# Relative-position bias terms of an attention kernel computed on four 32-key column tiles of TensorE instead of two 64-key ones

## The chip, the core and the metric

The kernel runs as one program on one core of a Trainium2 chip. The metric is the device time of one execution in microseconds (us); three executions were timed, and one more was recorded by the hardware profiler. The profile names the engines PE (TensorE's matmuls), PEld (TensorE's weight loads), DVE (VectorE), ACT (ScalarE), POOL (GpSimd) and SP (SyncE).

## The reference, cut to what matters

The program is a decoder layer of three parts: self-attention over 1024 rows with 16 heads of 8 dimensions and a relative-position term, cross-attention to a masked context, and a quantised feed-forward part, each followed by a layer norm. The change touches the first part alone:

```
qkv = q @ in_proj_weight.T + in_proj_bias
...
scores = jnp.einsum('bhid,bhjd->bhij', qh, kh)
pos = jnp.arange(l)
rel = jnp.clip(pos[None, :] - pos[:, None], -K, K) + K
bias_r = jnp.einsum('bhid,rd->bhir', qh, rel_pe)
bias = jnp.take_along_axis(bias_r, jnp.broadcast_to(rel[None, None], (b, h, l, l)), axis=-1)
attn = jax.nn.softmax(scores + bias, axis=-1)
out = jnp.einsum('bhij,bhjd->bhid', attn, v)
```

With K = 64 the bias depends on the distance only where query and key are less than 64 rows apart; farther away it is one of two values per query.

## The kernel before, in words

Self-attention runs in 8 stages: 4 groups of 4 heads (`hg`), each with 2 chunks of 512 queries (`c`). A stage has 8 tiles, one for each 128 keys (`J`). A tile's scores stand transposed, keys on partitions and 4 x 512 queries on columns, in four PSUM banks. TensorE writes them in three kinds of matmul: `far` (line 1679) and `near` (line 1676), bf16 with 120 contraction rows and 128 keys wide, which also carry the far bias and a guard through extra rows; and `bias` (line 1671), f32, which adds the distance-dependent term for blocks of 16 queries near the tile. A bias matmul contracts 16 queries x 8 dimensions = 128 rows, has 64 columns (4 heads x 16 queries) and is 64 keys wide: half `w` of the key tile goes to column tile `w` of the array. A fully near tile has 12 query blocks for each half; `score_plan` lists the halves' blocks in turn. Of the 8 tiles of a stage 4 have 12 steps of such blocks (in two of these, one half has only 8), one has 4, three have none: 736 bias matmuls in all 8 stages. An f32 matmul stands in the records as two passes, so there are 1472 records.

ScalarE takes each bank through Exp into `probs` (line 940). The `value` matmuls (line 1708) then multiply by `v_ext`: f32, 32 wide, the four heads on the four 32-wide column tiles of the array, 512 columns per head and tile in one to three pieces. They run one tile late, between the last two score slots of the next tile: in a tile with bias, right behind the bias matmuls.

Between them TensorE does side jobs for the next stage: `max` (line 1552, 512 columns, VectorE reduces the result at line 1189), `bias` (line 1561, 129 columns), `query` (line 1568) and `rows` (transposes, line 1574). Three PSUM banks serve them; a job waits until its bank was emptied three jobs ago. `timetable()` decides ahead, with the NS_ constants as costs, before which main matmul each job stands. Where a job falls into a run of bias or value matmuls (`IN_TILES`), it is issued as two 64-wide matmuls instead of one 128-wide; the planner charges `NS_TURN` for a change between 128-wide and narrower work, and nothing for one between 64 and 32:

```
if tiled != m[0]:
    pe += NS_TURN
    tiled = m[0]
```

`main_plan` marks both bias and value matmuls as tiled (`m[0]`).

Of the kernel before, what the change touches and what calls it, by code (L numbers as in the profile page):

```python
# [38 lines left out]
P = 128  # L39
# [4 lines left out]
KREL = 64  # L44
NREL = 2 * KREL + 1
G = 4
NG = H // G
NPART = 3
HALF = P // 2
NH = S // HALF  # L50
CROWS = NPART * NH
CPITCH = 64
KROWS = CROWS + NPART * NPART * D
KW = S + NREL
B16 = P // D
# [29 lines left out]
def score_plan(J, c):  # L85


    lo, hi = near_range(J, c)
    plan = []
    blocks = (hi - lo) // B16  # L90
    for t0 in range(0, blocks, 8):
        n = min(8, blocks - t0)
        pos = t0 * G * B16
        for g in range(G):
            plan.append((pos // 512, pos % 512, "near", g, lo + t0 * B16, n))
    pos = (hi - lo) * G
    for g in range(G):
        for a, b in ((c * CHUNK, lo), (hi, (c + 1) * CHUNK)):
            i = a
            while i < b:  # L100
                n = min(b - i, 512 - pos % 512)
                plan.append((pos // 512, pos % 512, "far", g, i, n))
                i += n
                pos += n

    halves = [range(max(lo, P * J + w * HALF - KREL), min(hi, P * J + (w + 1) * HALF + KREL), B16) for w in range(2)]
    for pair in zip_longest(*halves):
        for w, i in enumerate(pair):
            if i is not None:
                pos = (i - lo) * G  # L110
                plan.append((pos // 512, pos % 512, "bias", w, i, 1))
    return plan
# [139 lines left out]


NS_COLUMN = 0.4167
NS_BIAS = 67.0
NS_LEAST = 56.0
NS_TURN = 92.0
NS_THROUGH = 225.0
# [105 lines left out]
def build(nc, t):  # L364
# [8 lines left out]
    with ctx:  # L373
# [64 lines left out]
        pe_win = sbs("pe_win", [P, WIN], F32)  # L438
# [249 lines left out]
        TURNS, VALUES_IN, READY_CHUNKS, IN_TILES = timetable()  # L688
# [824 lines left out]
        def _(pe):  # L1513

            pe.wait_ge(ld_proj, 80)
            for w in range(2):
                for c in range(2):
                    mm = pe.matmul(ps[:, 2 * w + c, :], wT[:, w * E:(w + 1) * E], xT[:, c * 512:(c + 1) * 512], start=True, stop=True)  # L1518
# [3 lines left out]
            for J in range(NT):  # L1522
                out = ps[:, 4 + J // 4, (J % 4) * P:(J % 4 + 1) * P]
                pe.matmul(out, xT[:, J * P:(J + 1) * P], wT[:, 2 * E:3 * E], start=True, stop=False)
                mm = pe.matmul(out, ones_row[:, :], bv[:, :], start=False, stop=True)
# [52 lines left out]
            for k, (kind, u, c) in enumerate(first_plan()):  # L1578
                if k % FIRST_QUERY_STEP == FIRST_QUERY_STEP - 1 and k // FIRST_QUERY_STEP < QUERY_JOBS:
                    n = k // FIRST_QUERY_STEP  # L1580
# [15 lines left out]
            def side_jobs():  # L1596

                for k, (kind, s, u, c) in enumerate(JOBS):
                    hg = s // 2
                    if (kind, u) == ("bias", 0) and hg > 0:  # L1600
                        pe.wait_ge(rows_in, hg)
                    if kind == "rows" and u == 0:
                        pe.wait_ge(r_step, (s + 1) * R_STEPS)
                    if k >= len(SIDE):
                        taken, count = EMPTIED[k - len(SIDE)]
                        other = wide_ready if JOBS[k - len(SIDE)][0] == "query" else side_taken
                        pe.wait_ge(other if taken else side_used, count)
                    n = HALF if IN_TILES[k] else P
                    if kind == "max":
                        mm = max_job(side_bank(k), hg, u, c, n)  # L1610
                    elif kind == "bias":
                        mm = bias_job(side_bank(k), hg, u, n)
                    elif kind == "query":
                        mm = query_job(side_bank(k), hg, u, s % 2, n)
                    else:
                        mm = rows_job(side_bank(k), s % 2, u)
                    mm.then_inc(side_ready, 1)
                    yield
# [26 lines left out]
            def score_slot(T, s):  # L1645


                stage, J = T // NT, T % NT
# [3 lines left out]
                for at, (chunk, col, kind, g, i, n) in enumerate(ops):  # L1652
                    number = T * NCH + order.index(chunk)
                    dst = ps[:, SCORE_BANKS[number % len(SCORE_BANKS)], :]
# [3 lines left out]
                    if s == 0 and at == 0 and stage > 0 and J == 0:  # L1658

                        k = job_place("rows", stage)  # L1660
# [4 lines left out]
                    if kind == "bias":  # L1665
                        if J == first_near(stage % 2):

                            pe.wait_ge(wide_used, (stage + 1) * QUERY_JOBS)
                        x = (P * J - i) + (WIN - P - KREL)
                        rows = slice(g * HALF, (g + 1) * HALF)  # L1670
                        mm = pe.matmul(dst[rows, col:col + G * B16], pe_win[:, x + g * HALF:x + (g + 1) * HALF],  # L1671
                                       q_blk[:, i // B16 * G * B16:(i // B16 + 1) * G * B16],
                                       start=False, stop=True, skip_group_check=True)
                    elif kind == "near":
                        out = dst[:, col:col + n * G * B16].rearrange("p (a g b) -> p a g b", g=G, b=B16)[:, :, g, :]
                        mm = pe.matmul(out, kr(hg, g, J * P, P), qr(hg, g, i, n * B16).rearrange("p (a b) -> p a b", b=B16),  # L1676
                                       start=first, stop=True, skip_group_check=True)
                    else:
                        mm = pe.matmul(dst[:, col:col + n], kr(hg, g, J * P, P), qr(hg, g, i, n),  # L1679
                                       start=first, stop=True, skip_group_check=True)  # L1680
# [326 lines left out]
```

## Time and profile before

| what | value |
|---|---|
| three timed runs | 511.66, 513.92, 514.13 us; median 513.92 |
| the profiled execution: its own time | 513.2 us |
| the profiled execution: span of the instructions | 511.3 us |
| mean granted TensorE clock over the span | 0.878 |
| attention stages within the span | about 61.6 to 322.6 us |

The span leaves out 1.9 us of start and end. The profiled execution is 0.7 us faster than the median of the timed runs. A busy share counts an engine's instructions from start to end; matmuls overlap each other, so their spacing is read from starts.

### The profile page before, as it was taken

The page shows a single profiled execution, that of the slowest core. Times are in us where ns is not written, and L with a number is a line of the kernel's source. Part 1 is how long each engine was busy: PE and PEld are TensorE (multiplying, and loading weights), DVE is VectorE, ACT ScalarE, POOL GpSimd, SP SyncE. Part 2 cuts the span into 40 slices and gives each one's busy share as a digit, 9 for nine tenths or more (in the row PEclk, how much of TensorE's full clock was granted, in tenths as well). Part 3 has the DMA queues.
Part 4 walks back from the last instruction along what each step waited for, and adds up shares of the span by engine and source line. Part 5 has one row for each costly group of instructions (what it writes and reads, how often), then busy time and mean ns, then how long its engine had stood idle before and what let it go on. Part 6 is the DMA issues. An engine that isn't in the chain of part 4 may idle for free.

```text
span 511.3 us, 11138 instructions
## 1 busy us (share of the span) xinstructions
PE 430.5 (84%) x4427; PEld 240.2 (47%) x4428; DVE 355.4 (70%) x748; ACT 259.2 (51%) x460; POOL 113.1 (22%) x115
## 2 busy tenths in 40 slices
PE   5547499999999999999999999658999999952461
PEld 2311275357673466743776558546333433412231
DVE  1849789788987889877899150254456766759794
ACT  1401145865457754569545884102876766721332
POOL 3233133031130321303213000025005344311001
PEclk9657599999999999999999999757899999985555
DMA  5597820000000000000000000000000000000001
GB/s 127 145 202 179 195 86 3 2 2 3 2 3 1 3 3 1 3 1 1 2 3 3 1 1 3 1 1 1 8 1 2 14 8 8 15 1 1 0 0 41
DMA packets 10986, 13.75 MB, mean 27 GB/s; under 512 B 4892, under 2 KB 8573, under 8 KB 10365
## 3 DMA queue, kind: packets, MB, share of 16 engines
q1 hardware_dynamic: 10941, 13.11, 10.9%
q8 instruction: 33, 0.54, 0.5%
q14 instruction: 12, 0.10, 0.1%
HBM read 10.91 MB, written 2.20 MB: 26 GB/s over the span
## 4 chain that ended last, share of the span: by engine, by line
PE 75%; DVE 13%; issue 5%; POOL 2%; ACT 2%; DMA 1%; POOLq 0%; SPq 0%; DVEq 0%; ACTq 0%
PE ps L1708 13%; PE ps L1552 11%; PE ps L1671 11%; PE ps L1679 9%; PE ps L1795 7%; PE ps L1805 6%; PE ps L1676 3%; DVE half_max L1163 2%; PE ps L1561 2%; PE ps L1568 2%; DVE x_den_rec L1438 1%; PE ps L1518 1%; PE ps L1764 1%; POOL q_rows L782 1%; PE ps L1639 1%
## 5 line engine op out<-in xcount | busy, mean ns | idle before, releaser
L940 ACT ACTIVATE probs<-ps 128x512 f32<-128x512 f32 x256 | 138.0, 599 | 84.6 <-PE ps L1679 44.3
L1189 DVE TENSOR_REDUCE half_max<-ps 128x1 f32<-128x512 f32 x224 | 140.0, 682 | 16.2 <-PE ps L1552 15.0
L1552 PE MATMUL ps<-k_rows,q_rows 120*64 120x512 bf16 (+1 forms) x350 | 95.5, 405 | 3.2 <-DVE half_max L1163 3.0
L838 POOL TENSOR_TENSOR q_blk<-q_wide,dmask 128x512 f32<-128x512 f32 x32 | 40.8, 1275 | 173.0 <-ACT q_wide L922 156.1
L1671 PE MATMUL ps<-q_blk,pe_win 128*64 128x64 f32 x1472 | 74.4, 225 | 0.0
L1671 PEld LDWEIGHTS ps<-q_blk,pe_win 128*64 128x64 f32 x1472 | 67.3, 138 | 10.4 <-issue 2.5
L1708 PE MATMUL ps<-probs,v_ext 128*32 128x192 f32 (+3 forms) x960 | 72.2, 402 | 0.0
L1679 PE MATMUL ps<-q_rows,k_rows 120*128 120x64 bf16 (+7 forms) x376 | 65.5, 280 | 0.0
L1384 DVE TENSOR_TENSOR p_sum<-p_sum,xp 128x2048 f32<-128x2048 f32 x19 | 44.1, 2321 | 16.5 <-ACT xp L988 16.5
L1552 PEld LDWEIGHTS ps<-k_rows,q_rows 120*64 120x64 bf16 (+1 forms) x350 | 27.6, 106 | 36.9 <-DVE half_max L1189 15.7
L1679 PEld LDWEIGHTS ps<-q_rows,k_rows 120*128 120x128 bf16 x376 | 30.7, 100 | 26.7 <-ACT probs L940 12.4
L988 ACT ACTIVATE xp<-ps,tile_bias,rn_ctx 128x512 f32<-128x512 f32 x48 | 33.4, 777 | 14.6 <-PE ps L1795 14.3
L1170 DVE TENSOR_REDUCE bias_max<-ps 128x2 f32<-128x258 f32 x64 | 26.6, 420 | 13.6 <-PE ps L1561 13.1
L1561 PE MATMUL ps<-k_rows,q_rows 120*64 120x129 bf16 (+1 forms) x172 | 18.5, 232 | 13.6 <-issue 11.2
L1708 PEld LDWEIGHTS ps<-probs,v_ext 128*32 128x32 f32 x960 | 20.6, 108 | 18.1 <-issue 7.7
L988 ACT ACTIVATE xp<-ps,x_bias,rn_key 128x512 f32<-128x512 f32 x32 | 22.4, 781 | 10.7 <-PE ps L1795 10.7
L1795 PE MATMUL ps<-q_lat,kT_ctx 64*128 64x512 f32 x96 | 23.8, 615 | 0.5 <-issue 0.5
L1676 PE MATMUL ps<-q_rows,k_rows 120*128 120x128 bf16 (+1 forms) x288 | 24.1, 212 | 0.0
L1805 PE MATMUL ps<-xp,v_ctx 128*64 128x512 f32 x96 | 22.6, 602 | 0.0
L922 ACT ACTIVATE q_wide<-ps 128x512 f32<-128x512 f32 x28 | 16.8, 601 | 11.1 <-PE ps L1568 11.0
L1676 PEld LDWEIGHTS ps<-q_rows,k_rows 120*128 120x128 bf16 x288 | 19.8, 101 | 5.0 <-issue 0.6
L1561 PEld LDWEIGHTS ps<-k_rows,q_rows 120*64 120x64 bf16 (+1 forms) x172 | 10.2, 107 | 23.6 <-issue 13.5
(194 smaller groups left out, 515.4 us busy)
## 6 DMA issues: line engine op xcount, KB each, us to landing
k_rows<-k_parts_d SPq DMA_DIRECT2D x12, 216.2 KB
q_rows<-q_parts_d SPq DMA_DIRECT2D x4, 576.0 KB
k_rows<-in_onehot_dram SPq DMA_DIRECT2D x4, 432.4 KB
k_parts_d<-k_part SPq DMA_DIRECT2D x3, 288.2 KB, 3.1
cx<-in_ctx_dram SPq DMA_DIRECT2D x18, 48.0 KB, 1.8
q_parts_d<-q_part SPq DMA_DIRECT2D x3, 256.0 KB, 3.0
w_ffn<-in_w_ffn_dram SPq DMA_DIRECT2D x1, 768.0 KB, 5.2
xT<-in_xT_dram SPq DMA_DIRECT2D x1, 512.0 KB
```

The source lines that it names most:

```text
L838: pool.tensor_tensor(dst, src, mask, ALU.mult).then_inc(wide_used, 1)
L940: act.activation(probs[:, T % NBUF, c * 512:(c + 1) * 512], ps[:, SCORE_BANKS[n % len(SCORE_BANKS)], :], ACT.Exp).then_inc(scores_used, 1)
L988: ins = act.activation(xp[:, par, at:at + 512], psf[:, at:at + 512], ACT.Exp, bias=bias, scale=scale[:, h:h + 1])
L1189: dve.tensor_reduce(half_max[:, u, c:c + 1], src, AX.X, ALU.max).then_inc(side_used, 1)
L1384: dve.tensor_tensor(p_sum[:, :], p_sum[:, :], xp[:, par, :], ALU.add).then_inc(x_sums, 1)
L1552: mm = pe.matmul(out[a:a + n, :], qr(hg, u // NT, u % NT * P + a, n), kr(hg, u // NT, c * 512, 512), start=True, stop=True)
L1671: mm = pe.matmul(dst[rows, col:col + G * B16], pe_win[:, x + g * HALF:x + (g + 1) * HALF], q_blk[:, i // B16 * G * B16:(i // B16 + 1) * G ...
L1676: mm = pe.matmul(out, kr(hg, g, J * P, P), qr(hg, g, i, n * B16).rearrange("p (a b) -> p a b", b=B16), start=first, stop=True, skip_group_ ...
L1679: mm = pe.matmul(dst[:, col:col + n], kr(hg, g, J * P, P), qr(hg, g, i, n), start=first, stop=True, skip_group_check=True)
L1708: mm = pe.matmul(out, v_ext[:, hg % 2, J, g, :], rhs, start=(J == 0 and x == 0), stop=True, skip_group_check=True)
L1795: mm = pe.matmul(ps[:, 2 * c + h, :], keys[h * XD:(h + 1) * XD, :], q_lat[h * XD:(h + 1) * XD, c * 512:(c + 1) * 512], start=True, stop=True)
L1805: mm = pe.matmul(ps[h * XD:(h + 1) * XD, OB + c, :], vals[:, h * XD:(h + 1) * XD], xp[:, par, c * S + h * 512:c * S + (h + 1) * 512], star ...
```

## The change

Each bias matmul of 64 keys becomes two of 32 keys, on column tiles 0 to 3; the query blocks that are covered stay those of the half. Side jobs in tiled runs become four 32-wide matmuls instead of two 64-wide ones. The planner's cost of one bias matmul goes from 67 to 30 ns, and the plan of the side jobs is computed anew.

```
+QUARTER = 32
...
-    halves = [range(max(lo, P * J + w * HALF - KREL), min(hi, P * J + (w + 1) * HALF + KREL), B16) for w in range(2)]
-    for pair in zip_longest(*halves):
+    quarters = [range(max(lo, P * J + w // 2 * HALF - KREL), min(hi, P * J + (w // 2 + 1) * HALF + KREL), B16)
+                for w in range(P // QUARTER)]
+    for pair in zip_longest(*quarters):
...
-NS_BIAS = 67.0
+NS_BIAS = 30.0
...
-                    n = HALF if IN_TILES[k] else P
+                    n = QUARTER if IN_TILES[k] else P
...
-                        rows = slice(g * HALF, (g + 1) * HALF)
-                        mm = pe.matmul(dst[rows, col:col + G * B16], pe_win[:, x + g * HALF:x + (g + 1) * HALF],
+                        rows = slice(g * QUARTER, (g + 1) * QUARTER)
+                        mm = pe.matmul(dst[rows, col:col + G * B16], pe_win[:, x + g * QUARTER:x + (g + 1) * QUARTER],
```

The lines behind `QUARTER` move down by one or two: bias 1671 becomes 1673, value 1708 becomes 1710, `max` 1552 becomes 1554.

On TensorE, the run of bias matmuls of the third tile of the first stage and the value pieces of the tile before it stand so before (a row is a line, `out<-in`, the tile's width x columns, and how many follow each other):

```order
L1671 MATMUL ps<-q_blk,pe_win 64x64 x4
L1561 MATMUL ps<-k_rows,q_rows 64x129 x4
L1671 MATMUL ps<-q_blk,pe_win 64x64 x8
L1561 MATMUL ps<-k_rows,q_rows 64x129 x4
L1552 MATMUL ps<-k_rows,q_rows 64x512 x4
L1671 MATMUL ps<-q_blk,pe_win 64x64 x5
L1552 MATMUL ps<-k_rows,q_rows 64x512 x2
L1671 MATMUL ps<-q_blk,pe_win 64x64 x6
L1552 MATMUL ps<-k_rows,q_rows 64x512 x2
L1671 MATMUL ps<-q_blk,pe_win 64x64
L1708 MATMUL ps<-probs,v_ext 32x256 x4
```

and so in the changed kernel:

```order
L1673 MATMUL ps<-q_blk,pe_win 32x64 x9
L1563 MATMUL ps<-k_rows,q_rows 32x129 x8
L1673 MATMUL ps<-q_blk,pe_win 32x64 x16
L1563 MATMUL ps<-k_rows,q_rows 32x129 x8
L1554 MATMUL ps<-k_rows,q_rows 32x512 x4
L1673 MATMUL ps<-q_blk,pe_win 32x64 x2
L1554 MATMUL ps<-k_rows,q_rows 32x512 x4
L1673 MATMUL ps<-q_blk,pe_win 32x64 x8
L1554 MATMUL ps<-k_rows,q_rows 32x512 x4
L1673 MATMUL ps<-q_blk,pe_win 32x64 x13
L1710 MATMUL ps<-probs,v_ext 32x256 x4
```

The run holds twice the matmuls at half the width, and its last bias matmul and the first value matmul now have the same width.

On TensorE, the end of the bias run of the fourth tile of the first stage, with the value pieces behind it and the side jobs between these, stands so before:

```order
L1671 MATMUL ps<-q_blk,pe_win 64x64 x4
L1708 MATMUL ps<-probs,v_ext 32x256 x4
L1552 MATMUL ps<-k_rows,q_rows 64x512 x2
L1708 MATMUL ps<-probs,v_ext 32x192 x4
L1552 MATMUL ps<-k_rows,q_rows 64x512 x2
L1708 MATMUL ps<-probs,v_ext 32x64 x4
L1679 MATMUL ps<-q_rows,k_rows 128x192
```

and so in the changed kernel:

```order
L1673 MATMUL ps<-q_blk,pe_win 32x64 x5
L1710 MATMUL ps<-probs,v_ext 32x256 x4
L1554 MATMUL ps<-k_rows,q_rows 32x512 x4
L1710 MATMUL ps<-probs,v_ext 32x192 x4
L1554 MATMUL ps<-k_rows,q_rows 32x512 x4
L1710 MATMUL ps<-probs,v_ext 32x64 x4
L1681 MATMUL ps<-q_rows,k_rows 128x192
```

The jobs stand at the same places; the width, which changed five times between the bias run and the value pieces' end before, does not change there any more.

Over the whole order between the first score and the last value matmul, the width changes 208 times before: 64 to 32 at 56 places, 32 to 64 at 17, and between 128 and a narrower width at 135. In the changed kernel it changes 133 times, all between 128 and 32. Side jobs in narrow runs are 94 `max`, 22 `bias` and 10 `query` jobs before, and 98, 19 and 8 after.

## Rows read from the trace of the kernel before

**Rows 1.** The page's first part: busy us, share of the span, instructions of each engine.

```profile
PE 430.5 (84%) x4427; PEld 240.2 (47%) x4428; DVE 355.4 (70%) x748; ACT 259.2 (51%) x460; POOL 113.1 (22%) x115
```

**Rows 2.** Windows: stretch, its us, busy us of each engine, granted clock, DMA.

```profile
61.60:322.60 261.00, 260.71 (x3709) 159.03 (x3706) 197.26 (x426) 160.70 (x298) 53.54 (x53) 0.99 0.03 8
90.00:270.00 180.00, 179.71 (x2482) 105.73 (x2474) 152.18 (x331) 112.32 (x209) 38.84 (x39) 1.00 0.01 2
```

**Rows 3.** Groups of PE by line and form: count, busy us, mean ns, idle before.

```profile
L1671 PE MATMUL ps<-q_blk,pe_win 128*64 128x64 f32 x1472 | 74.4, 225 | 0.0
...
L1708 PE MATMUL ps<-probs,v_ext 128*32 128x512 f32 x192 | 25.6, 605 | 0.0
...
L1708 PE MATMUL ps<-probs,v_ext 128*32 128x64 f32 x192 | 7.4, 226 | 0.0
```

**Rows 4.** The chain that ended last: start us, us, what, with its count.

```profile
178.50 0.66 PE ps L1552 x6
...
299.60 1.00 PE ps L1708 x8
...
302.18 0.61 PE ps L1671 x8
...
304.78 1.55 PE ps L1671 x40
...
309.21 1.55 PE ps L1671 x48
...
315.53 1.01 PE ps L1708 x24
```

**Rows 5.** Timeline of PE in three narrow stretches: start us, us, what, count.

```profile
304.51 0.27 PE L1679 MATMUL ps<-q_rows,k_rows 120*128 120x256 bf16 x1
304.71 0.28 PE L1671 MATMUL ps<-q_blk,pe_win 128*64 128x64 f32 x2
...
306.11 0.22 PE L1671 MATMUL ps<-q_blk,pe_win 128*64 128x64 f32 x1
306.26 0.26 PE L1708 MATMUL ps<-probs,v_ext 128*32 128x64 f32 x4
...
306.79 0.54 PE L1708 MATMUL ps<-probs,v_ext 128*32 128x448 f32 x1
307.26 0.20 PE L1679 MATMUL ps<-q_rows,k_rows 120*128 120x64 bf16 x1
```

**Rows 6.** Timeline of PE from 83.2 us, value pieces with side jobs between.

```profile
83.32 0.64 PE L1708 MATMUL ps<-probs,v_ext 128*32 128x256 f32 x8
83.89 0.41 PE L1552 MATMUL ps<-k_rows,q_rows 120*64 120x512 bf16 x2
84.22 0.53 PE L1708 MATMUL ps<-probs,v_ext 128*32 128x192 f32 x8
84.69 0.41 PE L1552 MATMUL ps<-k_rows,q_rows 120*64 120x512 bf16 x2
85.03 0.32 PE L1708 MATMUL ps<-probs,v_ext 128*32 128x64 f32 x8
85.28 0.26 PE L1679 MATMUL ps<-q_rows,k_rows 120*128 120x192 bf16 x1
```

**Rows 7.** Timeline of PE from 278.6 us, a bias run behind a 64-wide job.

```profile
278.61 1.45 PE L1671 MATMUL ps<-q_blk,pe_win 128*64 128x64 f32 x44
```

**Rows 8.** Timeline of PEld at 122.9 us: weight loads of successive value passes.

```profile
122.91 0.18 PEld L1708 LDWEIGHTS ps<-probs,v_ext 128*32 128x32 f32 x7
...
122.97 0.13 PEld L1708 LDWEIGHTS ps<-probs,v_ext 128*32 128x32 f32 x4
```

**Rows 9.** The side jobs' wait in PE's sequencer, and PE's timeline around its last one.

```profile
L1607 PEldq EVENT_SEMAPHORE  x10: 51/51/51, 90.6 to 282.0; - x10
...
281.99 0.91 PE L1671 MATMUL ps<-q_blk,pe_win 128*64 128x64 f32 x22
282.83 0.62 PE L1574 MATMUL ps<-identb,r_part 128*128 128x128 bf16 x8
```

## The prediction, made before the change was run

> **What bounds the kernel now.** Start with the busy shares [rows 1]: TensorE 84%, VectorE 70%, ScalarE 51%. A mean over the span hides stages, so go to the windows [rows 2]. In the attention stages TensorE is busy 260.71 of 261.00 us at a granted clock of 0.99, and between 90 and 270 us, where all engines work in step, VectorE is busy 152.18 of 180 us (85%) and ScalarE 112.32 (62%). The clock there is 1.00, the higher of its two levels, so no time can come from it. What TensorE saves in these 261 us comes off the end, unless VectorE or ScalarE cannot follow.
>
> "Busy" does not say that TensorE streams columns all the time, because matmuls overlap. For that, look at starts. Three narrow stretches [rows 5] show two neighbours of different width each. A 128-wide matmul of 256 bf16 columns starts at 304.51, the first 64-wide one 0.20 us later; three jobs of 512 bf16 columns take 0.66 us [rows 4], 0.43 ns a column, so its 256 are 0.11, and 0.09 are left. A 64-wide bias pass starts at 306.11, the first 32-wide value pass 0.15 later; a pass of bias takes 0.058 (below), 0.09 are left. A value pass of 448 columns starts at 306.79, the next 128-wide matmul at 307.26; at 0.846 ns a column (below) it takes 0.38, again 0.09. So each change of width costs about 0.095 us in which the array does nothing, also the change from 64 to 32. Over the attention stages 208 such changes are 20 us.
>
> **A bias pass, two tiles wide.** The run of 44 records [rows 7] follows a job of its own width, so no change stands in it. 44 records two abreast are 22 passes; from the first start to the last there are 21 intervals in 1.45 - 0.225 us (the mean duration, [rows 3]), so 58.3 ns a pass, 117 ns for a step of two passes. A full run of 24 passes takes 1.55 us on the chain until the value pieces come through [rows 4]: 24 x 58.3 ns is 1.40, and 0.15 is fixed. The short run (8 records, 4 lone blocks, 8 passes) takes 0.61: 0.47 and 0.14 fixed. The fixed part is the change to 32 (0.095) and about 0.05 of first weight loads that nothing covers. The run of 40 records also takes 1.55: in 4 of its 12 steps one tile works alone, and the step is no shorter. The time is therefore set by the steps, not by the number of instructions; the change keeps the 12 steps.
>
> **A pass, four tiles wide.** The trace has this very shape: value matmuls are f32, 128 contraction rows, 32 wide, four abreast, and some have 64 columns. Mean durations of 605 ns for 512 columns and 226 for 64 [rows 3] give 0.846 ns a column, 54 ns for 64. A tile's value work of 1024 column-passes takes 1.00 us in 2 passes (8 records) and 1.01 in 6 (24 records) [rows 4]: four more passes cost 0.01, 2.5 ns each. So 54 + 2.5 = 56.5 ns. The weight loads of two successive passes start at 122.91 and 122.97 [rows 8], which agrees to the rounding. I take 56.5 ns; the bounds are 54, the columns alone, and 58.3, today's pass.
>
> **The sum.** In 8 stages there are 32 runs of 24 passes and 8 runs of 8.
> - Full run: 24 x 56.5 ns + 0.03 for the first 32-wide loads (half of 0.05, rounded up) = 1.39 instead of 1.55; and the value pieces behind it lose their own uncovered first load of about 0.03 (1.00 us is 0.866 of columns, 0.095 of change, 0.03 to 0.04 rest). 0.16 + 0.03 = 0.19, x 32 = 6.1 us.
> - Short run: 8 x 56.5 ns + 0.03 = 0.48 instead of 0.61, and 0.03: 0.16 x 8 = 1.3 us.
> - Side jobs between value pieces, at 17 places. In [rows 6] the stretch from 83.32 to 85.28 is 1.96 us: columns 0.87, two jobs of 0.22 (three of them take 0.66, [rows 4]) 0.44, and 0.65 for five changes with their loads, 0.13 each. Four of the five go, two per job: 0.26 x 17 = 4.4 us.
> - Side jobs inside bias runs: 0.22 each before [rows 4], and four 32-wide matmuls stream the same 512 columns at the same time, so nothing. Twice as many instructions are covered by the array's streaming as long as they arrive in time (first rival). The new plan moves jobs by a few matmuls and has two changes to 128 fewer (0.2, left out).
> - Against it: jobs come 4 to 5% closer together in time, so some will find VectorE or ScalarE not done. Below: nothing. Above: all that is saved (second rival). VectorE was idle in 15% of the time [rows 2], so I take 1.5 us, nearer the lower end.
>
> 6.1 + 1.3 + 4.4 - 1.5 = 10.3 us. The profiled execution took 513.2 us, 0.7 less than the median of the timed runs: 502.9 there, about **503.5 us** against 513.9 (2.0% less). About 0.5% (2.6 us) is what a measurement of this kernel can tell from no change.
>
> **Rivals.**
>
> *Instructions do not arrive in time (slower).* A full run has 24 passes x 4 tiles x (load and matmul) = 192 instructions instead of 96. The densest steady pace in the trace is 88 instructions in 1.225 us [rows 7], 13.9 ns each. How far ahead the sequencer works is seen at 282.0: it is at the wait of a side job while the first of the 22 bias passes that stand before that job begins [rows 9], some 40 instructions ahead. The other 152 must be supplied during the run. The sign turns where they cost the 1.39 us plus the 10.3 / 32 = 0.32 that all else saves per run: 1.71 / 152 = 11.3 ns an instruction. Were 13.9 ns the limit, a run would take 2.11 us, 0.72 more, x 32 = 23 us: 526.5 us. For it: nothing denser is seen for longer than some 20 instructions. Against it: with a tile alone the pace is half and the step takes as long, so 13.9 is not a limit but what two tiles ask for; and the weight loads and matmuls of a value pass of four tiles, 8 instructions, follow each other within 0.06 us [rows 8]. Chance 0.13.
>
> The Trainium skill, page "TensorE: Matmul & The Clock Gate", section "Wait — 56ns, not 53.3ns?", speaks for this rival: starts of matmuls never come closer than about 25 ns. By it a step of 8 passes would take 200 ns instead of 117; over 416 steps that is an estimated 35 us more, near 540 us in all. This case's trace disagrees for matmuls on different column tiles: four value matmuls are begun within 0.02 us (their row lasts 0.26 with a mean of about 0.24 for one, [rows 3, 5]).
>
> *Supply limits in part.* Between 9.1 and 11.3 ns an instruction the run gets longer than 1.39 but not by all that is saved: 504 to 513, say 508. Chance 0.06.
>
> *VectorE becomes the bound (no change).* Of a stage of 32.6 us (261 / 8) it works 27.6. After the change a stage is 31.3, and the share 88%. If the order of jobs leaves it no more room than now, the seven stages with side jobs give all back and only the last, without them, gains 4 x 0.19 + 0.16 = 0.9 us: 513 us. For it: 85% is high for an engine fed in a fixed order. Against: TensorE has 0.0 us idle before bias and value matmuls [rows 3], so nothing is waited for there now. Chance 0.05.
>
> *Width is not what costs (the change does not do what it is priced for).* If going from f32 bias to f32 value or to bf16 jobs costs 0.095 us whatever the width, only passes and loads gain: 832 passes x 1.8 ns and 40 x 0.02, 2.3 us, 511.5. Against it: three 64-wide bf16 jobs stand within an f32 run of 64 at 0.22 us each [rows 4], just their columns. Chance 0.04.
>
> **Chances and range.** Forecast 0.72; the rest as above. Faster by over 0.5%: forecast and partial supply, 0.78 and some of the last rival's, 0.80. Slower by over 0.5%: 0.13. Within 0.5%: 0.07. The forecast's own range is 500 (no waits, 54 ns a pass) to 508 (three times the waits, 58.3 ns). To leave out no more than 2 in 10 it has to reach over the cases of no change but not over the slower one: 499.5 to 513.
>
> **What the profile after would show.** Bias line: 2944 records; a run of 96 records takes 1.36 to 1.42 us on the chain, with value pieces starting one pass (0.06) behind the last bias pass instead of 0.15. Value work behind a bias run: 0.97 instead of 1.00, with the change to 128 after it. The stretch of [rows 6]: about 1.44 instead of 1.96. VectorE's busy share in the middle stages: 88%. Granted clock: still 1.00. Wrong would be: bias passes of 80 ns or more late in a run but dense at its start (supply); weight loads of side jobs that wait for VectorE's reduce by several us more in total; or a gap of 0.15 left between bias and value (width).

## The result, and the profile after

Four runs of the changed kernel gave 494.71 to 499.22 us, median **495.1 us**; four of the kernel before, on the same chip, 511.66 to 514.13, median 512.88. The ratio is 0.967, 95% interval 0.963 to 0.971. The prediction said 2.0% less and 499.5 to 513 us; it is 3.3% less, outside that range. The direction was right, the size was not.

The profiled executions took 513.2 us (before) and 495.1 us (after), 18.1 us apart. Three marks on TensorE split them: the first score matmul, the last value matmul, the end of the span.

| stretch of the span, us | before | after | difference |
|---|---|---|---|
| up to the first score matmul | 61.38 | 60.22 | -1.2 |
| attention, first score to last value matmul | 260.23 | 247.76 | -12.5 |
| behind the last value matmul | 189.73 | 185.25 | -4.5 |

The prediction had -10.3 for attention and nothing for the other two rows. The page's first part for the changed kernel (busy us, share of the span, instructions), against [rows 1]:

```profile
PE 413.3 (84%) x6183; PEld 236.9 (48%) x6184; DVE 354.0 (72%) x748; ACT 258.9 (52%) x460; POOL 113.3 (23%) x115
```

TensorE's share did not move: it lost 17 us of busy time in a span that lost 18. Its instructions grew by 1756, 1472 of them bias records. The windows show where it stays the bound; of before, all of attention, with busy us per engine, granted clock, DMA share and GB/s:

```profile
61.38:321.61 260.23, 259.94 (x3706) 158.72 (x3704) 197.48 (x428) 160.70 (x298) 53.54 (x53) 0.99 0.03 8
```

and of after, all of attention and the middle stages that [rows 2] show of before:

```profile
60.22:307.98 247.76, 247.30 (x5466) 157.99 (x5464) 196.47 (x430) 160.56 (x298) 53.76 (x53) 0.99 0.03 10
90.00:270.00 180.00, 179.54 (x4004) 113.58 (x4008) 160.66 (x351) 115.66 (x214) 43.57 (x44) 1.00 0.01 3
```

In the middle stages VectorE is now busy 160.66 of 180 us (89%, predicted 88%) and TensorE still 179.54, so TensorE keeps its place as the bound; the clock is 1.00 there, the higher of its two levels, as before. The bias line as a group (count, busy us, mean ns, idle before):

```profile
L1673 PE MATMUL ps<-q_blk,pe_win 128*32 128x64 f32 x2944 | 72.2, 220 | 0.0
```

Twice the records of [rows 3] in 72.2 us instead of 74.4: a record is no shorter (220 ns, 225 before), but four now run side by side. The chain in two full bias runs with the value work behind each, and then at the end of attention (start us, us, what):

```profile
295.33 1.48 PE ps L1673 x96
296.81 0.86 PE ps L1710 x16
297.67 0.19 PE ps L1681
...
299.90 1.48 PE ps L1673 x96
301.37 0.87 PE ps L1710 x24
302.24 0.14 PE ps L1681
...
305.98 0.87 PE ps L1710 x20
306.84 0.58 PE ps L1641 x4
...
307.45 0.47 DVE den_rec L1254
...
309.45 0.61 DVE o_grp L1236
...
310.20 1.96 PE ps L1737 x16
```

A full run and the value work behind it take 2.34 us, from 295.33 to 297.67 and again from 299.90 to 302.24. In [rows 4] the same pair is 1.55 + 1.00 = 2.55. The chain cuts the pair at another point than before, so only the sum compares.

TensorE's timeline shows the cut itself in the first of these runs and two other places (start us, us, what, count):

```profile
80.84 0.41 PE L1710 MATMUL ps<-probs,v_ext 128*32 128x256 f32 x3
80.89 0.22 PE L1673 MATMUL ps<-q_blk,pe_win 128*32 128x64 f32 x1
80.95 0.59 PE L1710 MATMUL ps<-probs,v_ext 128*32 128x256 f32 x5
81.28 0.48 PE L1554 MATMUL ps<-k_rows,q_rows 120*32 120x512 bf16 x4
81.50 0.59 PE L1710 MATMUL ps<-probs,v_ext 128*32 128x192 f32 x8
81.83 0.48 PE L1554 MATMUL ps<-k_rows,q_rows 120*32 120x512 bf16 x4
82.05 0.38 PE L1710 MATMUL ps<-probs,v_ext 128*32 128x64 f32 x8
82.36 0.26 PE L1681 MATMUL ps<-q_rows,k_rows 120*128 120x192 bf16 x1
...
83.99 0.58 PE L1673 MATMUL ps<-q_blk,pe_win 128*32 128x64 f32 x14
84.36 0.36 PE L1710 MATMUL ps<-probs,v_ext 128*32 128x192 f32 x2
84.41 0.23 PE L1673 MATMUL ps<-q_blk,pe_win 128*32 128x64 f32 x2
84.46 1.03 PE L1710 MATMUL ps<-probs,v_ext 128*32 128x192 f32 x14
85.43 0.82 PE L1681 MATMUL ps<-q_rows,k_rows 120*128 120x512 bf16 x3
...
295.26 1.55 PE L1673 MATMUL ps<-q_blk,pe_win 128*32 128x64 f32 x96
296.63 1.05 PE L1710 MATMUL ps<-probs,v_ext 128*32 128x192 f32 x16
297.61 0.26 PE L1681 MATMUL ps<-q_rows,k_rows 120*128 120x192 bf16 x1
```

The full run goes from 295.26 to 296.63, 1.37 us for 24 passes, and the value pieces follow without a gap. The short run with its value work lasts from 83.99 to 85.43, 1.44 us. Before it took 0.61 + 0.99 = 1.60 on the chain, the first of them in [rows 4] and the second right behind it:

```profile
302.79 0.99 PE ps L1708 x8
```

The stretch that answers to [rows 6], two jobs between value pieces, lasts from 80.84 to 82.36, 1.52 us instead of 1.96; each job now adds 0.22 (81.28 to 81.50), just its columns.

The end of attention differs in a way that the prediction had not looked at. On the chain of before it reads:

```profile
320.17 1.87 PE ps L1708 x40
322.04 0.58 PE ps L1639 x4
...
322.64 0.47 DVE den_rec L1252
...
324.65 0.61 DVE o_grp L1234
...
325.39 3.62 PE ps L1735 x16
```

L1639 transposes a normalised output tile; VectorE then divides (`den_rec`, `o_nat`) and writes `o_grp`, without which L1735 cannot start. Before, its last two matmuls (four records) stand behind the last value piece. In the changed kernel the same matmuls (L1641) stand ahead of the last tile's two value pieces, and VectorE works while TensorE does those. From the last value matmul's start to L1735 it was 3.78 us (321.61 to 325.39); to L1737 it is now 2.22 (307.98 to 310.20). The order of the two kernels on TensorE, before:

```
L1708 MATMUL ps<-probs,v_ext 32x64 x4
L1708 MATMUL ps<-probs,v_ext 32x192 x4
L1708 MATMUL ps<-probs,v_ext 32x320 x4
L1639 MATMUL ps<-sel_nat,o_grp 128x36 x2
L1735 MATMUL ps<-sel_nat,o_grp 128x36 x8
```

and in the changed kernel:

```
L1710 MATMUL ps<-probs,v_ext 32x64 x4
L1641 MATMUL ps<-sel_nat,o_grp 128x36 x2
L1710 MATMUL ps<-probs,v_ext 32x192 x4
L1710 MATMUL ps<-probs,v_ext 32x320 x4
L1737 MATMUL ps<-sel_nat,o_grp 128x36 x8
```

The rest is TensorE's clock. Windows of the 40 us behind the last value matmul (busy us of PE, PEld, DVE, ACT and POOL, then the granted clock), of before:

```profile
321.61:361.61 40.00, 28.48 (x116) 20.43 (x110) 16.93 (x54) 7.87 (x14) 9.71 (x7) 0.63 0.00 1
```

and of after:

```profile
307.98:347.98 40.00, 29.47 (x130) 19.11 (x124) 17.90 (x55) 11.75 (x22) 9.71 (x7) 0.74 0.01 3
```

TensorE has little to do there and waits often; the clock goes between its two levels, 2.4 and 1.2 GHz (1.00 and 0.50), and was longer at the lower one before. Of the 4.5 us, 1.56 are the earlier start of L1737 and the other 2.9 the clock: piece by piece the two chains of the 42 us behind attention differ only in TensorE's pieces, 1.66 us of it in the 16 records of L1735 and L1737 (3.62 against 1.96).

### The profile page after: what moved, and what is told of

It reads as the page before. It is cut to its first block, busy times and chain, and to the rows that moved or that the text cites. A ratio compares the mean times of both kernels' runs of the same rounds, so it can differ in the third digit from the quotient of the medians.

```text
span 493.2 us, 14650 instructions
## 1 busy us (share of the span) xinstructions
PE 413.3 (84%) x6183; PEld 236.9 (48%) x6184; DVE 354.0 (72%) x748; ACT 258.9 (52%) x460; POOL 113.3 (23%) x115
## 4 chain that ended last, share of the span: by engine, by line
PE 74%; DVE 14%; issue 5%; POOL 2%; ACT 2%; DMA 1%; POOLq 0%; SPq 0%; DVEq 0%; ACTq 0%
PE ps L1710 12%; PE ps L1554 12%; PE ps L1673 10%; PE ps L1681 9%; PE ps L1797 7%; PE ps L1807 6%; PE ps L1678 3%; DVE half_max L1165 2%; PE ps L1563 2%; PE ps L1570 1%; DVE x_den_rec L1440 1%; POOL q_rows L784 1%; PE ps L1520 1%; PE ps L1641 1%; PE ps L1766 1%
## 5 line engine op out<-in xcount | busy, mean ns | idle before, releaser
L1554 PE MATMUL ps<-k_rows,q_rows 120*32 120x512 bf16 (+1 forms) x550 | 99.1, 394 | 3.2 <-DVE half_max L1165 3.0
L1710 PE MATMUL ps<-probs,v_ext 128*32 128x192 f32 (+3 forms) x960 | 76.1, 397 | 0.0
L1673 PE MATMUL ps<-q_blk,pe_win 128*32 128x64 f32 x2944 | 72.2, 220 | 0.0
L1673 PEld LDWEIGHTS ps<-q_blk,pe_win 128*32 128x32 f32 x2944 | 63.4, 110 | 9.8 <-issue 2.7
L1554 PEld LDWEIGHTS ps<-k_rows,q_rows 120*32 120x32 bf16 (+1 forms) x550 | 28.7, 97 | 30.3 <-DVE half_max L1191 10.3
L1172 DVE TENSOR_REDUCE bias_max<-ps 128x2 f32<-128x258 f32 x64 | 26.7, 421 | 12.2 <-PE ps L1563 11.3
L1710 PEld LDWEIGHTS ps<-probs,v_ext 128*32 128x32 f32 x960 | 29.1, 109 | 10.9 <-issue 4.2
L1563 PE MATMUL ps<-k_rows,q_rows 120*32 120x129 bf16 (+1 forms) x242 | 18.8, 227 | 12.9 <-issue 10.4
L1563 PEld LDWEIGHTS ps<-k_rows,q_rows 120*32 120x32 bf16 (+1 forms) x242 | 10.4, 99 | 23.8 <-issue 12.5
```

Source lines behind the costliest of these rows:

```text
L1554: mm = pe.matmul(out[a:a + n, :], qr(hg, u // NT, u % NT * P + a, n), kr(hg, u // NT, c * 512, 512), start=True, stop=True)
L1710: mm = pe.matmul(out, v_ext[:, hg % 2, J, g, :], rhs, start=(J == 0 and x == 0), stop=True, skip_group_check=True)
```

## The experiments

The theory: attention lost its time to the change of widths as predicted, and the stretch behind it got shorter because the new plan puts the last transposing matmuls ahead of the last value pieces. The rivals: the new plan itself also removed waits in attention; or the stretch behind attention differs by chance, with the clock. In the tables "attention" and "behind" are the two lower rows of the table above, from each kernel's profile.

**The order at the end of attention, in both kernels.** `timetable()` issues a transposing matmul when their share done falls behind the share of main matmuls done times 1.05. In the kernel before, this factor alone was raised:

```
-                late = (k - len(side)) / len(nat) < (i - nat_from) / (len(main) - nat_from) * 1.05
+                late = (k - len(side)) / len(nat) < (i - nat_from) / (len(main) - nat_from) * 1.15
```

> The kernel before, with one factor of the planner changed so that the last two of the 48 recorded passes' worth of o_grp transposing jobs (two matmuls, line 1639) stand before the last value pieces and not behind them, as in the changed kernel; widths are untouched. Theory 1 (the changed kernel's plan, not its widths, shortened the part behind attention by taking these two matmuls off the end): the stretch from the last value matmul to the start of line 1735 goes from 3.8 to about 2.2 us, 1.6 us less in all; if TensorE's clock then also falls later, up to 3.2 less: ratio 0.994 to 0.997, attention itself unchanged at 260.2 us from first score to last value. Theory 2 (the part behind attention got shorter by the clock's chance alone): ratio 0.999 to 1.001 beyond the scatter of either kernel.

In the changed kernel it was lowered, so that two transposing matmuls end behind the value pieces again:

```
-                late = (k - len(side)) / len(nat) < (i - nat_from) / (len(main) - nat_from) * 1.05
+                late = (k - len(side)) / len(nat) < (i - nat_from) / (len(main) - nat_from) * 0.9
```

> The changed kernel, with the same factor lowered so that two of these matmuls stand behind the last value pieces, as they did before the change. Theory 1: 1.6 to 3.2 us slower than the changed kernel, about 497 to 498 us, with attention unchanged at 247.8 us. Theory 2: as the changed kernel, 495.

The changed kernel was run once more, unchanged, beside them:

> The changed kernel once more, for the scatter of the parts outside attention. All theories: 494 to 499 us; attention (first score to last value) 247.8 us within 0.3. What differs between executions is the stretch before the first score (60.2 us in the changed kernel's profile, 61.4 in that of before) and the one behind the last value (185.3 against 189.7), each by 1 to 3 us with the granted clock. If the two stretches repeat to 0.3 us, the clock's chance is no explanation.

And it was run with the planner's cost of a bias matmul at half the old 67 ns, so that two 32-wide ones cost the planner what one 64-wide one did; widths and matmuls are those of the change:

```
-NS_BIAS = 30.0
+NS_BIAS = 33.5
```

> The changed kernel with the planner's cost of a bias matmul at 33.5 ns, so that a bias run costs in the plan what it cost before (24 x 67 = 48 x 33.5) and the side jobs stand nearly where they stood; width changes 135 instead of 133; the two last transposing matmuls are behind the last value pieces. Theory 1 (widths and passes give the attention's gain, the plan gives only the end): attention 247.8 to 248.5 us, all in all 1.6 to 3.2 us slower than the changed kernel, 497 to 498. Rival (the new plan gives a good part of the attention's gain, by fewer waits): attention 250 us or more, in all above 499.

These four shared 11 runs of the kernel before (median 513.03):

| kernel | median us (range, runs) | ratio to before, interval | attention | behind |
|---|---|---|---|---|
| before, last transposing matmuls earlier | 507.35 (505.82 to 510.29, 6) | 0.989, 0.987 to 0.992 | 260.74 | 186.13 |
| after, last transposing matmuls later | 498.98 (498.04 to 499.28, 5) | 0.973, 0.971 to 0.975 | 247.54 | 188.27 |
| after, unchanged | 495.64 (495.00 to 499.01, 6) | 0.968, 0.966 to 0.971 | 247.99 | 185.33 |
| after, planner's cost 33.5 | 501.36 (500.64 to 503.40, 4) | 0.978, 0.975 to 0.981 | 250.92 | 188.25 |

Moving them forward in the kernel before takes 5.7 us off its median, and moving them back in the changed one adds 3.3 us; attention stays within 0.5 us in both. Both are a little more than expected. In the first the matmuls moved further than in the changed kernel: L1735 starts 1.34 us behind the last value matmul, 2.44 earlier than before, so 3.3 of the 5.7 us are not this direct effect. (Its profiled execution is the slowest of its six, so its profile shows less than the 5.7.) The chain of the first, at the end of attention, has no L1639 behind the value pieces any more:

```profile
320.85 1.91 PE ps L1708 x40
...
322.78 0.70 DVE o_grp L1234
...
323.62 1.99 PE ps L1735 x16
```

and the chain of the second has it there again:

```profile
307.35 1.00 PE ps L1710 x16
308.35 0.58 PE ps L1641 x4
...
310.96 0.61 DVE o_grp L1236
...
311.70 2.59 PE ps L1737 x16
```

In the second the wait for `o_grp` accounts for 1.56 of the 2.94 us that it is longer behind attention than the unchanged kernel (3.78 instead of 2.22 up to L1737); the other 1.4 us are the clock, as with the 16 records of L1737, 2.59 instead of 1.96 us. In these two, then, the clock went with the order; whether it always does is taken up below. The changed kernel's repetition has its first score matmul at 60.39 us and 185.33 us behind attention, within 0.2 us of the first profile; by the expectation this speaks against chance. But both profiles are of executions near 495 us. Of the ten executions of this kernel the three above 498 us had a mean granted clock of 0.881 to 0.884, the other seven 0.886 to 0.890, so the clock does fall differently in one and the same kernel.

The run with the old cost is a miss for the theory: attention is 250.92 us, above the 250 that spoke for the rival. With the widths of the change and a plan made at the old cost, attention is 9.3 us shorter than before; the new plan's order gives 3.2 more. The stretches of attention in which nothing streams can be estimated from the starts and columns of the matmuls (0.4167 ns a column as in the planner, twice that for an f32 pass, and twice as much again at the lower clock). They sum up to 24.3 us in this kernel and 22.5 in the changed one, 1.8 of the 3.2 us; 0.6 of that is a single wait early on (below). The remaining 1.4 us is time in which columns do stream, and its place was not found.

**The price of a width.** In the changed kernel, side jobs in narrow runs were issued 64 wide again, two for each, which brings the changes from 133 to 347:

```
-                    n = QUARTER if IN_TILES[k] else P
+                    n = HALF if IN_TILES[k] else P
```

> The changed kernel with the bias matmuls 32 wide on four tiles, but side jobs in narrow runs as two 64-wide matmuls again; the plan is that of the changed kernel, so every instruction stands where it stood. Width changes between first score and last value: 347 instead of 133. Theory (a change of width costs 0.095 us and 0.02 to 0.035 of first loads, whichever widths): 214 more, 25 to 28 us, attention 273 to 276 us instead of 247.8, in all 520 to 523 us. Rival (the gain is that of four short loads and passes abreast, and changes between 64 and 32 are cheap): attention 248 to 250, in all 496 to 498.

In the kernel before, with 64-wide bias matmuls, the jobs alone were made 32 wide, four for each, which brings the changes from 208 to 344:

```
-                    n = HALF if IN_TILES[k] else P
+                    n = HALF // 2 if IN_TILES[k] else P
```

> The kernel before with the other half of the change alone: bias matmuls stay 64 wide on two tiles, side jobs in narrow runs become four 32-wide matmuls; the plan is that of before. Width changes: 344 instead of 208. Theory: 136 more at 0.115 to 0.13 us, 16 to 18 us, attention 276 to 278 us instead of 260.2, in all 529 to 531 us: either half of the change alone is a loss. Rival (narrower work is better by itself): attention 255 to 260.

One execution each: 526.15 and 528.30 us, at a granted clock of 1.00 and 0.99 in attention, as in the others. Attention takes 277.12 us in the first, a little above what was expected and 29.4 more than in the changed kernel for 214 more changes, 0.137 us each. In the second it takes 278.16, 17.9 more than before for 136 more changes, 0.132 each. TensorE's timeline of the first, where two 64-wide jobs stand between value pieces:

```profile
86.80 0.59 PE L1710 MATMUL ps<-probs,v_ext 128*32 128x256 f32 x5
87.32 0.41 PE L1554 MATMUL ps<-k_rows,q_rows 120*64 120x512 bf16 x2
87.66 0.53 PE L1710 MATMUL ps<-probs,v_ext 128*32 128x192 f32 x8
88.12 0.41 PE L1554 MATMUL ps<-k_rows,q_rows 120*64 120x512 bf16 x2
```

From the job's start to the next value piece it is 0.34 us, as before in [rows 6] (83.89 to 84.22), where the changed kernel has 0.22 with the same 512 columns. Either half of the change by itself is thus slower than the kernel before by 14.3 and 16.5 us: bias and jobs have to have the same width as the value pieces.

The same estimate of stretches without columns shows that the change gains by this. Where the width changes, the median stretch is 0.097 to 0.098 us in each of the 14 profiles of this study. Before, the 208 such stretches sum up to 20.8 us, in the changed kernel the 133 to 13.1: 7.7 us of attention's 12.5. The other stretches went from 12.0 to 9.5 us, and the time in which columns stream from 227.5 to 225.2.

**The planner's cost alone, in the kernel before.** 60 instead of 67 ns, widths as before:

```
-NS_BIAS = 67.0
+NS_BIAS = 60.0
```

> The kernel before with the new plan alone: the planner's cost of a bias matmul 60 ns instead of 67 (as 30 for half of one), everything else of before. Width changes 216 instead of 208, and the two last transposing matmuls before the last value piece. Theory 1 (the plan is worth 3 us in attention because the old one made TensorE wait for VectorE once TensorE was faster, and 3 to 5 behind attention because of the two matmuls): here TensorE is not faster, so attention stays within 1 us of 261 (8 changes more, 1 us), and the part behind it gets 3 to 4 us shorter: 509 to 511 us. Rival (the new plan is better by itself in attention): attention below 258.5, in all 506 or less.

It gave 510.44 us (508.98 to 511.21, 7 runs) against 511.83 (13 runs), ratio 0.996, interval 0.994 to 0.998. Attention is 260.69 us, 0.5 more than before, and behind it 186.78, 2.95 less: this plan, too, has the last transposing matmuls ahead of the last two value pieces, and L1735 starts 2.22 us behind the last value matmul, 1.56 earlier. The new plan did not shorten attention here; it shortened what follows, by that order, though the medians are only 1.4 us apart.

**Those matmuls earlier still, in the changed kernel.**

```
-                late = (k - len(side)) / len(nat) < (i - nat_from) / (len(main) - nat_from) * 1.05
+                late = (k - len(side)) / len(nat) < (i - nat_from) / (len(main) - nat_from) * 1.2
```

> The changed kernel with the planner's factor for the transposing matmuls at 1.2 instead of 1.05, so that the last of them stand before the value pieces of the last tile but one, and 2 width changes fewer. Expected, if the end of attention waits for VectorE to empty what these matmuls write: from the last value matmul to the start of line 1737 1.3 us instead of 2.2, attention 0.2 us shorter; 1 us faster than the changed kernel, 494.5 against 495.6, more if the clock falls later. If that end is already free of them: 495.6.

495.86 us (495.07 to 496.92, 5 runs), ratio 0.968, interval 0.966 to 0.970: the same as the changed kernel. L1737 starts 1.34 us behind the last value matmul instead of 2.22, but attention is 248.81, 1.05 longer, 0.85 of it in two waits at 66.45 and 70.47 us of the kind described next.

**Four plans for the same widths.** How much of attention's 3.2 us comes from the cost that the planner is given? A full run of 48 bias matmuls takes 1.37 us, 28.5 ns each, which is neither the 30 of the change nor the 33.5 of the run above.

```
-NS_BIAS = 30.0
+NS_BIAS = 26.0
```

> The changed kernel with the planner's cost of a bias matmul at 26 ns instead of 30. Computed work is the same, 133 changes of width as there, and the last two transposing matmuls stand ahead of the last value piece as there, so the stretch behind attention should be alike (185 to 186 us) and only the waits in attention can differ. A full run of 48 bias matmuls was measured at 1.364 us, 28.4 ns each, so this cost is 2.4 ns too low (the old one, 33.5, was 5.1 too high and cost 3.2 us of attention). Theory 1, the plan's waits grow with the distance of its cost from the measured one: attention 248.5 to 250, the whole 496 to 498. Theory 2, each plan is a draw and the constant says nothing: attention anywhere from 247 to 251, in no order with the constant.

```
-NS_BIAS = 30.0
+NS_BIAS = 28.5
```

> The changed kernel with the planner's cost of a bias matmul at 28.5 ns, the measured one, instead of 30; 131 changes of width. Theory 1: the fewest waits of these plans, attention 246.5 to 247.8 (247.8 to 248.0 at 30), the whole 494 to 495.5. Theory 2: no order with the constant.

```
-NS_BIAS = 30.0
+NS_BIAS = 31.5
```

> The changed kernel with the planner's cost of a bias matmul at 31.5 ns instead of 30; 133 changes of width. Theory 1: between the plan at 30 (247.8 to 248.0) and that at 33.5 (250.9): attention 248.3 to 249.8, the whole 496 to 497.5. Theory 2: no order with the constant.

```
-NS_BIAS = 30.0
+NS_BIAS = 28.5
...
-NS_TURN = 92.0
+NS_TURN = 97.0
```

> The changed kernel with the planner's cost of a bias matmul at 28.5 ns and of a change of width at 97 instead of 92, both as measured; 133 changes. Theory 1: as with 28.5 alone or a little better, attention 246.3 to 247.8, the whole 493.5 to 495.5. Theory 2: no order with the constants.

| planner's cost, ns | median us (range, 4 runs) | ratio to before, interval | attention | early wait in it | behind |
|---|---|---|---|---|---|
| 26 | 497.13 (496.02 to 497.65) | 0.969, 0.966 to 0.972 | 249.16 | 1.46 | 186.58 |
| 28.5 | 496.86 (495.47 to 499.73) | 0.971, 0.966 to 0.975 | 247.62 | none | 185.44 |
| 28.5, change 97 | 496.92 (495.11 to 499.64) | 0.970, 0.964 to 0.975 | 249.15 | 1.29 | 184.91 |
| 31.5 | 499.33 (497.92 to 501.20) | 0.973, 0.969 to 0.976 | 250.14 | 1.12 | 188.44 |

The expectation missed in part: the plans at 31.5 and at 28.5 with 97 have a longer attention than theory 1 allowed, and three of the four are slower in all than it said. Three of the plans lose 1.1 to 1.5 us in waits between 65 and 72 us that do not go with the plan's fit. TensorE's timeline of the plan at 31.5 (the bracket gives the idle time before the row and what ended it):

```profile
66.33 0.30 PE L1673 MATMUL ps<-q_blk,pe_win 128*32 128x64 f32 x3 [0.95 <-issue]
```

"issue" means that it waited for nothing that the profile shows. (At 28.5 with 97 the profile puts the longer of two waits down to ScalarE instead.) In this kernel the input queue keeps the DMA engines 86 to 100% busy from 64 to 65.5 us. In the changed kernel the stretch has no such wait, and the queue is at 44% from 65 to 65.5. But the busy queue alone does not make the wait: in the changed kernel with the transposing matmuls later it is at 100% from 65 to 65.5 us as well, and TensorE does not wait. What separates the plans is a packet of the instruction queue that the page calls q8. This queue moves 33 packets of 16 KB in the kernel before and 47 in the changed one, 1.42 times as many, while TensorE's matmul and weight-load records grew 1.40 times, from 8855 to 12367; so they seem to be TensorE's instructions. In the five kernels with an early wait (26, 28.5 with 97, 31.5, 33.5, and the transposing matmuls earlier still) the first of these packets in attention starts at 63.84 to 65.30 us, and TensorE goes on 2.4 to 2.6 us behind that start. In the other five with 32-wide bias it starts at 62.39 to 63.05. That the instructions came late fits all ten, but no run moved the packet alone, so the cause is not shown. Without the early wait, attention is 247.7 us at 26, 247.6 at 28.5, 247.9 at 28.5 with 97, 247.8 and 248.0 at 30, 249.0 at 31.5 and 250.3 at 33.5. So in these profiles, one of each plan, too high a cost lengthens attention, in the order of the cost, and one that is too low by 2.4 ns does not; the second half of the theory is wrong. None of these plans is faster than the changed kernel.

The plan at 31.5 also shows the clock by itself. Its end of attention is in the order of the changed kernel, L1737 starts the same 2.22 us behind the last value matmul, and yet it takes 188.44 us from that matmul to the end, 3.2 more. Its window of 40 us, against the two shown above:

```profile
310.30:350.30 40.00, 29.48 (x116) 20.48 (x110) 17.62 (x54) 8.82 (x17) 9.70 (x7) 0.62 0.01 2
```

and its chain at L1737, 3.62 us where the changed kernel took 1.96:

```profile
311.77 0.61 DVE o_grp L1236
...
312.52 3.62 PE ps L1737 x16
```

The clock was at 0.62 instead of 0.74 with the same order and the same wait. So the clock is not fixed by the order. Over all profiles of this study, the four with two transposing matmuls behind the last value piece take 186.6 to 189.7 us behind attention, mean 188.2; the ten that have them earlier take 184.5 to 188.4, mean 185.9. The order is worth 2.3 us on the mean, 1.6 of them directly; only the 1.6 are shown, as the two groups overlap by almost 2 us. The rest of what one pair of profiles shows is where the clock happened to fall, and what decides that stays open.

## Why the prediction missed

**The steps inside attention were sized right.** A pass of four tiles at 56.5 ns: a full run with its value work came out at 2.34 us where 1.39 + 0.97 = 2.36 was predicted, 0.21 less than before instead of 0.19; 32 of them make 6.7 us, predicted 6.1. The short run with its value work lost 0.16, as predicted; 8 make 1.3. Two jobs between value pieces lost 0.44 instead of 0.52, 0.22 a job instead of 0.26; 17 make 3.7, predicted 4.4. The sum is 11.7 us, predicted 11.8.

**The waits, at the old cost.** The run with the planner's cost at 33.5 lost 9.3 us in attention, 2.4 less than these steps make, where the prediction took 1.5 for waits. Stretches of over 0.06 us without columns and without a change of width, a rough measure of waits, sum up to 4.4 us before and 5.7 in this run, 1.3 more; 0.6 of them is the early wait that no row of before showed. The other 1.1 us were not found. The median of the run, 501.36 us, is 11.7 below the kernel before (513.03, run beside it) and inside the range of the prediction, so up to here the forecast of 10.4 would have been off by 1.3 us.

**The step that failed: "The new plan moves jobs by a few matmuls and has two changes to 128 fewer (0.2, left out)."** This term was put at nothing, and it measured 5.7 us: 501.36 with the plan made at 33.5 ns, 495.64 with the one made at 30. In attention the new plan is worth 3.2 us, of which 1.8 are stretches without columns. And it put the last transposing matmuls ahead of the last value pieces, which is worth 1.6 us behind attention directly and 2.3 on the mean of the profiles. The second effect could be seen ahead: the order showed the two rows L1639 change places with the value rows at the very end, and the chain of before had L1639, `den_rec` and `o_grp` one behind the other there. A job that stands behind the last piece of a long stage is on the path, and so is what waits for it.

**Everything outside attention was taken as unchanged.** Of the 7.8 us by which the forecast of 10.3 missed the 18.1 between the two profiles, only 2.2 lie in attention. Behind it, besides those 2.3 us, the two profiled executions are 2.2 apart; this goes with the clock, which was at its lower level for longer in the one. And 1.2 us lie ahead of attention, where both kernels issue the same instructions. This is hardly chance alone: the first score matmul starts at 61.3 to 61.9 us in the four profiles with 64-wide bias, at 60.0 to 60.7 in eight of the ten with 32-wide bias and at 61.2 and 61.3 in the other two. On the chains 0.8 us of the 1.2 is one wait for nothing that the profile shows, first before, then in the changed kernel:

```profile
28.52 4.44 issue
...
28.14 3.65 issue
```

Its cause stays open. The whole is then 9.3 + 3.2 + 2.3 + 2.2 + 1.2 = 18.2 us, against the 18.1 between the two profiles. Of this, the widths, the plan in attention and 1.6 of the 2.3 are shown to come from the change. The medians of kernels that were run side by side need no such split: 11.7 us for the widths at the old cost and 5.7 for the plan make the 17.4 between 513.03 and 495.64. They hold what the clock and the stretch ahead of attention did, and how much of that would come back with every change of the same kind was not separated.

**The rivals.** *Instructions do not arrive in time* is refuted for the runs: 96 matmul records and as many weight loads in 1.37 us are 7.1 ns an instruction, well below the 11.3 ns at which the sign would have turned. Early in attention late instructions may have cost 0.6 to 1.5 us in some of the other plans. The floor of about 25 ns between starts, which the Trainium skill gives on the page "TensorE: Matmul & The Clock Gate" (section "Wait — 56ns, not 53.3ns?"), does not hold across column tiles here: 96 starts would take an estimated 2.4 us by it, and they took 1.37. *VectorE becomes the bound*: its share rose to 89%, but TensorE is still busy 179.54 of 180 us in the middle stages. *Width is not what costs* is refuted by the two halves of the change, 0.13 us for each change of width with its loads, whatever the widths or types on its two sides.

## What to carry to other kernels

Give neighbouring work on TensorE one tile width, even at the price of twice the instructions: a change of width cost 0.13 us here with the loads that it lays bare, and half the conversion cost more than none. When a change alters a planner's cost, compare the whole order and above all its last rows: moving two matmuls from behind the last piece of a long stage saved 1.6 us here. Where a tail leaves TensorE waiting, the clock alone moved the end by 3 us between kernels with the same order there, so an edit elsewhere is better judged on its own stretch of the trace than on the whole time.

## What the runs showed of the hardware

Four column tiles take 192 instructions, matmuls and weight loads, in 1.37 us, 7.1 ns each, and a pass of 64 f32 columns on four tiles is about as long as on two (57 ns, 1.37 us for 24 of them, against 58). Between matmuls of different width nothing streams for about 0.1 us: over the 14 profiles the medians of the estimate are 0.096 to 0.101 for the pairs of 128, 64 and 32.

Column tiles do not wait for each other as long as the width stays the same. At 84.36 us two value matmuls start on tiles that have no more bias blocks, and two bias matmuls of other tiles follow at 84.41, although in the program the value pieces stand behind all bias matmuls of the run. The Trainium skill, page "TensorEngine Tiling (Array Packing)", section "Key Properties", says that tiles work independently and that a change of tiling mode drains the engine; the trace agrees with both: a 64-wide job between 32-wide pieces costs 0.13 us more ahead of it (87.66 to 88.12, against 81.50 to 81.83 in the changed kernel) and 0.12 more behind it (0.34 against 0.22).

Early in attention TensorE stood for 0.6 to 1.5 us in five of the ten kernels with 32-wide bias, mostly with nothing to wait for that the profile shows. In these five a 16 KB packet of the instruction queue q8 started at 63.84 us or later, in the other five at 63.05 or earlier.
